# Three buffers instead of two for the scanned states of a bidirectional Mamba block

**Profile.** One profiled execution on the slowest core, in us unless ns is written; L12 is line 12 of the kernel. 1 busy time (PEld: TensorE's weight loads), 2 busy tenths in 40 slices (PEclk: granted clock), 3 DMA queues, 4 the chain that ended last, 5 costly groups with the idle time before them and its releaser, 6 DMA issues.

```text
span 1253.9 us, 16974 instructions
## 1 busy us (share of the span) xinstructions
PE 932.9 (74%) x5128; PEld 691.3 (55%) x5128; DVE 1099.3 (88%) x1185; ACT 887.3 (71%) x1319; POOL 742.3 (59%) x360
## 2 busy tenths in 40 slices
PE   6666657687868868668676887768776787766778
PEld 4465545555556555546445664555555566455557
DVE  1799999989988979999799997999979999999874
ACT  6675658868686876958678586876858688685653
POOL 0667577465866577555584557746576466756440
PEclk9777779899979999889898998889988899987889
DMA  4344334243353433433444342624325233434300
GB/s 172 126 119 134 119 131 137 91 134 112 111 167 108 124 111 127 118 116 112 110 136 115 104 135 84 164 87 131 117 91 169 92 114 118 141 112 125 102 26 9
DMA packets 82541, 145.75 MB, mean 116 GB/s; under 512 B 8880, under 2 KB 17328, under 8 KB 82352
## 3 DMA queue, kind: packets, MB, share of 16 engines
q1 hardware_dynamic: 82480, 145.08, 37.8%
HBM read 141.90 MB, written 3.15 MB: 116 GB/s over the span
## 4 chain that ended last, share of the span: by engine, by line
PE 26%; DVE 21%; issue 20%; ACT 14%; POOL 2%; DMA 1%; DVEq 1%; ACTq 0%; POOLq 0%; SPq 0%
DVE hc L1107 8%; PE yT L455 7%; DVE state L1094 6%; ACT decay L824 5%; PE bank L553 5%; PE bank L559 4%; DVE acc L1172 3%; PE bank L404 2%; ACT L824 2%; PE bank L437 2%; DMA x_in<-x_l 1%; PE bank L419 1%; DVE hc L1103 1%; PE bank L412 1%; DVE pick L1154 1%
## 5 line engine op out<-in xcount | busy, mean ns | idle before, releaser
L1425 POOL TENSOR_TENSOR drive<-du,b_sb 128x1024 f32<-128x1024 f32 x240 | 603.2, 2528 | 417.3 <-DVE hc L1107 384.5
L1094 DVE TENSOR_TENSOR_SCAN state<-decay,drive 128x1024 f32<-128x1024 f32 x256 | 585.7, 2288 | 56.0 <-issue 15.1
L824 ACT ACTIVATE decay<-delta,amat 128x510 f32<-128x510 f32 x480 | 309.9, 680 | 165.0 <-DVE state L1094 164.1
L1107 DVE TENSOR_TENSOR hc<-state,c_sb 128x1024 f32<-128x1024 f32 x240 | 337.3, 1405 | 1.8 <-PE yT L455 1.1
L455 PE MATMUL yT<-wt,hc 128*128 128x128 f32 x1920 | 276.8, 303 | 69.8 <-DVE hc L1107 69.6
L455 PEld LDWEIGHTS yT<-wt,hc 128*128 128x128 f32 x1920 | 251.6, 159 | 113.8 <-DVE hc L1107 80.1
L553 PE MATMUL bank<-h2T,wt 128*128 128x512 f32 x222 | 124.4, 668 | 91.1 <-DVE acc L1170 35.9
L404 PE MATMUL bank<-hT,wconv 128*128 128x512 f32 x256 | 123.7, 633 | 0.7 <-issue 0.7
L559 PE MATMUL bank<-wt,g 128*128 128x128 f32 x880 | 108.4, 277 | 17.8 <-ACT g L879 12.8
L559 PEld LDWEIGHTS bank<-wt,g 128*128 128x128 f32 x880 | 102.3, 192 | 27.8 <-ACT g L879 20.3
L553 PEld LDWEIGHTS bank<-h2T,wt 128*128 128x128 f32 x222 | 38.3, 205 | 125.2 <-DVE acc L1170 41.7
(11 more groups left out here) (217 smaller groups left out, 1215.3 us busy)
## 6 DMA issues: line engine op xcount, KB each, us to landing
b_sb<-bc_rows SPq DMA_DIRECT2D x256, 256.0 KB, 3.4
c_sb<-bc_rows SPq DMA_DIRECT2D x256, 256.0 KB, 3.5
wt<-wpack SPq DMA_DIRECT2D x1, 2304.0 KB, 10.3
x_in<-x_l SPq DMA_DIRECT2D x8, 256.0 KB, 4.9
x<-x_l SPq DMA_DIRECT2D x7, 256.0 KB, 2.7
out_l<-acc SPq DMA_DIRECT2D x7, 256.0 KB, 6.2
bc_rows<-xdbl SPq DMA_DIRECT2D x16, 64.0 KB, 3.2
wt<-wpack SPq DMA_DIRECT2D x1, 966.0 KB, 5.3
```

Source lines behind the costliest of these rows:

```text
L824: nc.scalar.activation(seqs(decay, r)[:, k, :, here], delta[:, d, k, :].rearrange("p (b t) -> p b t", b=CB)[:, :, here], ACT.Exp, scale=am ...
L1094: nc.vector.tensor_tensor_scan(state[:, n % SB, :][:, rng], decay[:, n % DRING, :][:, rng], drive[:, r, :][:, rng], 0.0, ALU.mult, ALU.add ...
L1107: nc.vector.tensor_tensor(hc[:, n % HB].rearrange("p k (b t) -> p k b t", b=CB), seqs(state, n % SB), c_sb[:, n % CRING, :].rearrange("p ( ...
L1425: nc.gpsimd.tensor_tensor(seqs(drive, r), du[:, d].rearrange("p k (b t) -> p k b t", b=CB), b_sb[:, r, :].rearrange("p (b t) -> p b t", b= ...
```

**Old kernel.**

- median of three runs: 1256.47 us
- profiled execution: 1255.68 us, span 1253.9 us
- VectorE (DVE) busy: 1099.3 us, 88%
- TensorE (PE) busy: 932.9 us, 74%
- ScalarE (ACT) busy: 887.3 us, 71%
- GpSimd (POOL) busy: 742.3 us, 59%
- scans, 256: 585.7 us, mean 2288 ns
- products `hc` in two forms, 240 + 16: 337.3 + 22.2 us, means 1405 and 1385 ns
- `drive`, 240 + 16: 603.2 + 39.4 us, means 2528 and 2480 ns

**Task.**

```python
A = -jnp.exp(Alog)
def step(h, ins):
    d_t, B_t, C_t, u_t = ins
    dA = jnp.exp(d_t[:, :, None] * A)
    h = h * dA + (d_t * u_t)[:, :, None] * B_t[:, None, :]
    y_t = jnp.einsum('bdn,bn->bd', h, C_t)
    return (h, y_t)
...
y_fwd = _mamba_dir(x, inW_f, ...)
y_bwd = jnp.flip(_mamba_dir(xb, inW_b, ...), axis=1)     # xb = x flipped in time
return 0.5 * (y_fwd + y_bwd)
```

**Patch.**

`state` has three buffers instead of two. The buffer of a step is its number in the iteration modulo three, so step 0 always begins with buffer 0; since 32 is not a multiple of three, steps 0 and 1 take buffers that were last used two steps earlier, and their scans wait for the product of two steps earlier, as before. All others wait for the product of three steps earlier.

```diff
-SB = 2
+SB = 3
...
+        def place(d, n):
+
+            return (NS * d + n) % SB
+
+        def reuse(d, n):
+
+            return SB if NS * d + n >= NSTEP % SB else NSTEP % SB
...
                 dve.wait_ge(drive_done, t + 1)
                 if head >= SB:
-                    dve.wait_ge(hc_done, t - SB + 1)
+                    dve.wait_ge(hc_done, t - reuse(d, n) + 1)
                 rng = slice(None, None, -1) if d else slice(None)
-                nc.vector.tensor_tensor_scan(state[:, n % SB, :][:, rng], decay[:, n % DRING, :][:, rng],
+                nc.vector.tensor_tensor_scan(state[:, place(d, n), :][:, rng], decay[:, n % DRING, :][:, rng],
                                              drive[:, r, :][:, rng], 0.0, ALU.mult, ALU.add).then_inc(scan_done, 1)
 
-            def times_c(t, q, n, head):
+            def times_c(t, q, d, n, head):
...
-                nc.vector.tensor_tensor(hc[:, n % HB].rearrange("p k (b t) -> p k b t", b=CB), seqs(state, n % SB),
+                nc.vector.tensor_tensor(hc[:, n % HB].rearrange("p k (b t) -> p k b t", b=CB), seqs(state, place(d, n)),
```

More of the change, by code:

```diff
@@ L1102, in times_c @@
                 if first_chunk(q - 2 * LC - 1):
-                    nc.vector.tensor_tensor(hc[:, n % HB].rearrange("p j (k t) -> p j k t", k=ND), pairs(state, n % SB),
+                    nc.vector.tensor_tensor(hc[:, n % HB].rearrange("p j (k t) -> p j k t", k=ND), pairs(state, place(d, n)),
                                             c_sb[:, n % CRING, :].rearrange("p (j t) -> p j t", j=2).unsqueeze(2)
@@ L1301, in iteration @@
                     if not (first and s == 0):
-                        times_c(t - 1, 2 * i + (s - 1) // NS, (s - 1) % NS, s - 1 if first else HB)
+                        times_c(t - 1, 2 * i + (s - 1) // NS, (s - 1) % NSTEP // NS, (s - 1) % NS, s - 1 if first else HB)
                     for piece in (DVE_LAST if last else DVE_SIDE).get(s, "").split():
@@ L1342, in _ @@
             iteration(NCH - 1, NEXT, last=True)
-            times_c(NSTEP * NCH - 1, 2 * NCH - 1, NS - 1, HB)
+            times_c(NSTEP * NCH - 1, 2 * NCH - 1, 1, NS - 1, HB)
             t_gate(1)
```

**Estimate beforehand.** VectorE, busy 88% of the span, was taken to pace the kernel. Freed scans gave 5 x 0.18 us x 8 iterations = 7.2 us, about 6 us after later ScalarE and TensorE waits: 1250.5 us, between 1242 and 1256.

**Effect.** The edit saved 1.2% of the run time.

The changed kernel takes 1241.35 us (median of four runs, 1236.34 to 1243.82) against 1256.38 us (four runs, 1254.94 to 1256.59): ratio 0.9878, 95% interval 0.9846 to 0.991, so 15 us or 1.2% faster. The profiled execution was the fastest of the four: 1236.34 us, span 1234.5 us against 1253.9 us. What the two traces show is therefore some 4 us more than what the medians differ by.

A forecast was written before the change was run, and what follows sets the result against it.

The forecast's parts named there:

- The direction: Whole kernel: faster by over 0.2% with 0.76, within 0.2% with 0.17, slower with 0.07.
- the mechanism: On VectorE, a third buffer lets scans wait for an older product, long done, in 30 of 32 steps.
- A freed scan: On VectorE, a scan not waiting for the product just ahead should start 0.18 us earlier.
- Where a drive of GpSimd is released by the product's end: Steps with a drive beside the scan: the step lasts 3.56 us whatever the scan does; product only waits longer.
- Four or five free scans per iteration: Of some 20 scans directly following a product, four or five have no drive or `decay` wait and gain 0.18 us each.
- x 8 iterations: Last factor of the sum: 5 x 0.18 us gained in each of 8 iterations, 7.2 us in all.
- the other side: Strongest case for slower: products shifted into drives they just missed, up to 1 us each, 1261 us; slower 0.07.

**Why the prediction was wrong, and what of it held.**

The time was forecast at 1250.5 us, with 1242 as the lowest; it was 1241.35. The direction and the mechanism held, the size was less than half.

**The main cause, shown.** VectorE runs both scan and product, and with two state buffers each scan waits for the product issued just ahead of it. A scan that waits so starts 0.10 us after that product's end; without the wait it starts 0.08 us before it. With the third buffer kept and the old wait put back alone, the kernel took 1256.77 us, as before the change (ratio 1.0006, 0.9996 to 1.0015). So the 15 us come from the wait, and none that the interval would show from the buffer's place. How the shorter wait makes 15 us: between a third and a half of it lies in the first of the eight iterations, where two products slip in ahead of a long instruction of GpSimd that they just missed before.

**A freed scan, one that no longer waits for the product just ahead, starts 0.18 us earlier.** Right: 0.10 us after became 0.08 us before the product's end.

**Where a drive of GpSimd is released by the product's end, nothing is gained.** Right: such products end 3.58 us apart, 3.57 before, though they start earlier (they take 1.45 us instead of 1.26). In a kernel with the shorter wait at 26 of the 32 scans of an iteration (not at those of steps 11, 17, 20 and 31, and not in the first iteration), the distance between product ends stayed the same nearly everywhere; only one pair of products kept about 0.3 us per iteration. By its time (1239.41 us, 1242.44 us with the old wait everywhere, intervals overlapping) a gain of up to 3 us can't be excluded. The Trainium skill, SBUF — State Buffer, section "Who interferes with whom", says that VectorE instructions with two SBUF inputs contend with a GpSimd instruction that reads SBUF, that the ports the two share are an exclusive lock, and that the order of issue decides who blocks. The trace agrees: a product that came 0.15 us after a drive's start took 3.26 us, one that came 0.06 us ahead of it 1.19 us, and then the drive took 3.35 us instead of 2.34.

**Four or five free scans per iteration.** Slightly too many for the second to the eighth iteration: three of 32 show the gain cleanly. With only the scans of steps 11, 17, 20 and 31 freed there, three of the four brought 0.19 to 0.23 us each time, 4.2 us in all, and later products took most of it back in the one trace. The median was 3.8 us lower (1238.6 against 1242.44 us, intervals overlapping). The forecast had 5 x 0.18 us in each iteration and 1 or 2 us taken back.

**"x 8 iterations" is the step that failed.** The sum took five freed scans of 0.18 us in every iteration, and so the first iteration as one like the others, at 0.9 us. It is 7.3 us shorter in the trace, and with the shorter wait in that iteration alone it was 7.2 us shorter and the kernel took 1251.1 us, 5.0 us less than before (ratio 0.9953, 0.9933 to 0.9974). There GpSimd computes three drives in a row, and two products had come just after the next drive began; 0.2 us earlier they come just before it, 2.3 us each. This could have been read from the trace of before: a product of 3.26 us beginning 0.15 us after a drive marks a place where 0.2 us can be worth ten times as much. It need not: in three of the later iterations the product of step 4 ended 2.3 us earlier in the same way, and the next one gave 2.0 us back.

**Shifts of the routing were put at nothing.** For the other side the prediction had the earlier products run into drives that they had missed, 1 us each. The shifts went both ways, and most went the good way. In step 12 a routing operation of 0.19 us was caught behind GpSimd's `du` for 2.2 us in five iterations of the trace before and in three of the trace after. With `du` made to wait for the routing, the old kernel took 1242.44 us and the changed one 1230.51 us: 11.9 us apart by the medians instead of 15. In the traces of these two, where no routing operation is caught, the first iteration is 8.6 us shorter with the change (about 0.9 us of it came in a run without the shorter wait there too) and the seven others 3.8 us together. So, as an estimate, of the 15 us some 5 to 7 are the first iteration's, about 4 or less the other freed scans', and some 3 to 6 the routing's (3 by the medians, 6 by the ratios to the kernel before); the last share is the least certain, as which iterations have one caught changed even with the old wait kept (six of them instead of five, at 1256.77 us). It is argued, not shown, that it makes the changed kernel's runs differ (1236 to 1244 us).

**What to carry to other kernels.**

A ring with one buffer more can pay even when one engine both writes and reads it, as it takes the wait off the instruction just ahead; it pays nothing where an instruction of another engine, released by the same event, sets the next end. Before one iteration's sum is multiplied by their number, look at the first and the last, and at instructions far longer than their median: where one missed its turn by less than the shift, the shift can be worth the whole wait, unless the next instruction gives it back. A small operation that can fall behind a long one of an engine that it contends with is worth an order of its own: one such wait took 13.7 us off the kernel before.

**What the runs showed that was not expected.**

- A wait on the instruction just ahead costs VectorE 0.18 us at 128 x 1024. The Trainium skill, VectorE: DVE Perf Modes, section "The DRAIN you can't avoid", tells of eight copies with a semaphore after each that took no longer than with one after the last. It also says that a next instruction which is not held starts earlier, and with that the trace agrees (0.08 us before the end). For a scan that waits for the product just ahead, the wait is not free here, and the measurement decides: 0.10 us after the end with it, 0.08 us before the end without. Both kernels signal after every product; only what the scan waits for differs.
- Making GpSimd wait longer made the kernel faster: 1256.1 to 1242.44 us, and 1241.35 to 1230.51 us with the change.
- After 6.28 us of idle time TensorE ran two matmuls of 128 x 512 at a granted clock of 0.50 in 2.08 us; after 2.85 us of it, at 1.00, in 1.12 us. But the stretch of 26 matmuls that these two begin took 6.60 us (mean granted clock 0.56) and 5.41 us (0.68), and with the routing kept out of the way 5.36 us (0.69), though its first two ran at 0.50 there too. So the clock of the first matmuls behind an idle time doesn't tell what the stretch costs; the mean over it does. Step 16 behind it took 7.33, 6.12 and 6.06 us.
